# Graph layer with messages written to ranked places in eight tables and summed by a last stage

**Trace summary.** The page is one execution under the profiler, slowest core; times in us unless marked ns, Lnnn a source line. Parts: engine busy times, 40 slices in busy tenths (PEclk is TensorE's granted clock), DMA queues, the critical chain, the costliest instruction groups (busy, mean ns, idle before and its releaser), DMA issues. The chain is left out here.

```text
span 4238.4 us, 85839 instructions
## 1 busy us (share of the span) xinstructions
PE 3030.2 (71%) x18617; PEld 2264.5 (53%) x18617; DVE 2497.0 (59%) x14193; ACT 1872.7 (44%) x4874; POOL 2607.4 (62%) x1673
## 2 busy tenths in 40 slices
PE   0117777777777777777777777776777708999999
PEld 0015555556555555565555565555555505666666
DVE  1537777777777677777777777677777653111110
ACT  0006555565655655556566656565655500000000
POOL 0708888888888888888888888888878810000000
PEclk9757777777777777867777777777777658999999
DMA  4536666665666666666666666666666517676665
GB/s 43 146 93 102 94 93 94 96 96 95 96 91 94 95 94 97 96 93 95 94 97 95 96 95 96 89 95 97 96 94 94 69 54 293 247 284 250 254 260 210
DMA packets 628355, 515.46 MB, mean 122 GB/s; under 512 B 459450, under 2 KB 617747, under 8 KB 619476
## 3 DMA queue, kind: packets, MB, share of 16 engines
q1 hardware_dynamic: 330915, 420.22, 32.1%
q0 software_dynamic: 235456, 47.11, 24.7%
q10 hardware_dynamic: 61925, 47.34, 3.5%
HBM read 417.71 MB, written 96.70 MB: 121 GB/s over the span
## 5 line engine op out<-in xcount | busy, mean ns | idle before, releaser
L665 POOL DMA_INDIRECT msg_acc<-sums,target x1600 | 2520.9, 1576 | 598.7 <-issue 437.3
L728 PE MATMUL ps_rows<-window,dst_t 128*128 128x168 bf16 x4800 | 573.8, 300 | 478.2 <-DVE msg L973 477.3
L728 PEld LDWEIGHTS ps_rows<-window,dst_t 128*128 128x128 bf16 x4800 | 522.6, 127 | 560.7 <-issue 301.0
L1595 PE MATMUL ps_prop<-chunk,y_parts 125*96 125x504 fp8e4 (+1 forms) x3000 | 622.5, 367 | 0.0
L750 PE MATMUL ps_count<-code_hot,hi_hot 128*128 128x400 bf16 x1800 | 496.1, 392 | 172.6 <-ACT slab L831 172.6
L967 DVE TENSOR_SCALAR target<-firsts,trash 125x8 int32<-125x8 f32 x200 | 51.9, 260 | 841.9 <-DMA msg_acc<-sums,target 841.9
L738 PE MATMUL ps_sum<-msg,same 125*125 125x49 f32 x3200 | 518.7, 330 | 4.8 <-issue 4.8
L738 PEld LDWEIGHTS ps_sum<-msg,same 125*125 125x125 f32 x3200 | 511.6, 252 | 5.2 <-issue 5.2
L939 DVE TENSOR_SCALAR code_hot<-code_iota,code_in 128x400 bf16<-128x400 f16 x1800 | 502.5, 333 | 0.0
L814 ACT ACTIVATE gate<-ps_gate,adapt_cw,edge_cols 125x48 f32<-125x48 f32 x1600 | 496.8, 408 | 0.0
L1595 PEld LDWEIGHTS ps_prop<-chunk,y_parts 125*96 125x96 f16 x3000 | 361.4, 123 | 237.1
(11 more groups left out here) (186 smaller groups left out, 3352.2 us busy)
## 6 DMA issues: line engine op xcount, KB each, us to landing
chunk<-counts SPq DMA_DIRECT2D x55, 3150.0 KB, 10.0
dst_keys<-dst_rows SPq DMA_DIRECT2D x200, 250.0 KB
src_keys<-src_rows SPq DMA_DIRECT2D x200, 244.1 KB
hi_keys<-hi_rows SPq DMA_DIRECT2D x200, 244.1 KB
counts<-slab ACTq DMA_DIRECT2D x200, 200.0 KB
attr<-in_edge_attr_dram SPq DMA_DIRECT2D x200, 156.2 KB
msg_acc<-sums,target POOLq DMA_INDIRECT x1600
window<-node_parts SPq DMA_DIRECT2D x200, 126.0 KB
```

The lines of the kernel that those rows point to most:

```text
L665: p.indirect_dma_start(msg_acc[k], bass.IndirectOffsetOnAxis(ap=target[:, par, i:i + 1], axis=0), sums[:, par, i, :], None, compute_op=ALU ...
L728: m = t.matmul(ps_row[:, i // RB, GW * (i % RB):GW * (i % RB + 1)], dst_t[:, par, TE * i:TE * i + P], window[:, par, k, :], start=(k == 0) ...
L1595: m = t.matmul(ps[0:2 * H, n % BANKS, 0:w], y_parts[:, s % 2, j, :], source[:, :, j, :], start=(j == 0), stop=(j == LO - 1))
```

**Starting point.**

| | us |
|---|---|
| median of 3 runs | 4239.96 |
| profiled execution / its span | 4240.32 / 4238.4 |
| setup, to about | 205 |
| loop of 200 halves, about 205 to 3409 | 3204 |
| last GpSimd scatter issued at | 3407.08 |
| node stage, about 3413 to 3504 | 91 |
| the three sums of the tables, each 128 partitions less 3, 2450 fp32 elements | 2.71 each |
| propagation, to the end | about 734 |

**Reference program.**

```python
def _L0_gnn_ref(h, edge_index, edge_attr, distances, atom_z, node_mult, ...):
    src, dst = (edge_index[0], edge_index[1])
    gate = jax.nn.silu(edge_attr @ W1.T + b1) @ W2.T + b2
    ei, ej = emb[atom_z[src]], emb[atom_z[dst]]
    gate = gate + jnp.sum(ei * (ej @ adaptW.T), axis=-1, keepdims=True)
    cw = jnp.where(distances < CUTOFF, 0.5 * (jnp.cos(jnp.pi * distances / CUTOFF) + 1.0), 0.0)
    mj = node_mult[dst]
    msg = gate * h[dst] * (cw * mj)[:, None]
    agg = jax.ops.segment_sum(msg, src, num_segments=N)
    tot = jax.ops.segment_sum(mj, src, num_segments=N)
    agg = agg / jnp.clip(tot, 1e-08, None)[:, None]
    x = h + agg
    ...  # layer norm, gamma, beta

def _L1_gnn_ref(x, edge_index):   # self loops are added to row and col
    ...
    for _ in range(5):
        m = jax.ops.segment_sum(w[:, None] * h[row], col, num_segments=n)
        h = (1.0 - ALPHA) * m + ALPHA * x

h = jnp.maximum(_layernorm(x), 0.0)
x = x + _L0_gnn_ref(h, edge_index, edge_attr, ...)
h = jnp.maximum(_layernorm(x), 0.0)
x = x + _L1_gnn_ref(h, edge_index)
```

**Change tried.** The messages are no longer added up inside a tile. The source node is split as lo * 125 + hi with 50 values of lo; each tile position (stream) of a half has its own DRAM table with 640 rows for each lo. An edge gets the next free row of its bucket (`place` = lo * 640 + rank), found by matmuls on the one-hot of lo with a running count (`cum`), and its message is written there by an indirect DMA without an add; the hi of its source travels in column 50. After the loop a new stage reads the eight tables back in 100 units of 20 tiles of 128 rows, splits them into three bf16 parts (both subtractions on VectorE), and sums the rows of equal hi by matmul with one-hots built on VectorE (14 tiles) and ScalarE (6 tiles). The setup zeroes the eight tables and counts the buckets, so that a bucket of over 640 rows takes the other branch. The four loads and three sums of the node stage are gone. Within a half the ranks and types of the next half come right behind its rows, and rows, messages and gates go in bands of three tiles.

```diff
+MW = H + 2
+CAP = 5 * P
+TAB_ROWS = LO * CAP
-MTAB = 4
...
+    msg_tab = [nc.dram_tensor(f"msg_tab{c}", (TAB_ROWS + P, MW), F32).ap() for c in range(HT)]
...  # setup, ScalarE
-                    for t in msg_acc:
-                        a.dma_start(t.rearrange("(p r) f -> p (r f)", p=P), zeros[:, :]).then_inc(zeroed, 16)
                     root(a, 1)
+                    for table in msg_tab:
+                        for c, end in zero_pieces:
+                            a.dma_start(table[0:TAB_ROWS, :].rearrange("(p r) f -> p (r f)", p=P)[:, c:end],
+                                        zeros[:, 0:end - c]).then_inc(zeroed, 16)
...  # setup, TensorE, before the other order matmuls
+                    for j in range(LO):
+                        t.wait_ge(bucket_ready, j + 1)
+                        for n in range(4):
+                            m = t.matmul(ps_q[0:LO, 0:T // 4], one_column[:, LO - 1 - j:2 * LO - 1 - j],
+                                         in_bucket[:, j % 3, T // 4 * n:T // 4 * (n + 1)], start=(j == 0 and n == 0),
+                                         stop=(j == LO - 1 and n == 3))
+                        m.then_inc(bucket_mm, 1)
...  # setup, VectorE
+                    link(v.tensor_copy(lo_keys, lo_c[:, :]))
+                    for j in range(LO):
+                        if j >= 3:
+                            v.wait_ge(bucket_mm, j - 2)
+                        v.tensor_scalar(in_bucket[:, j % 3, :], lo_keys, float(j), None, ALU.is_equal
+                                        ).then_inc(bucket_ready, 1)
...  # node stage
-                    for i in range(MTAB):
-                        sp.dma_start(tabs[:, i, :], msg_acc[i][0:N, :].rearrange("(p j) f -> p (j f)", j=LO)
-                                     ).then_inc(tabs_in[i], 16)
...  # layer1_windows, SyncE, after the loop
+        for c in range(HT):
+            sp.wait_ge(scattered[c], NH * SCATTERS)
+        for u in range(UNITS):
+            if u >= RING:
+                sp.wait_ge(unit_mm, u - RING + 1)
+            j = u // 2
+            for n in range(HT // 2):
+                sp.dma_start(parts_in[:, u % RING, 0, n * TILES:(n + 1) * TILES, :].rearrange("p t f -> p (t f)"),
+                             msg_tab[u % 2 * (HT // 2) + n][j * CAP:(j + 1) * CAP, :].rearrange("(p t) f -> p (t f)", p=P)
+                             ).then_inc(unit_in[u % RING], 16)
...  # GpSimd
-        def scatter(h, par, first=False):
-            p.wait_ge(sum_sb, h + 2)
+        def scatter(h, par):
             p.wait_ge(target_ready, h + 1)
-            for i in range(HT):
-                k, turn = i % MTAB, i // MTAB
-                if turn or not first:
-                    p.wait_ge(added[k], h * ADDS + 16 * turn)
+            for g in BANDS:
+                p.wait_ge(msg_ready, h * NBAND + g + 1)
+                p.sem_inc(passed, 1)
+                for i in range(HT)[band(g)]:
+                    p.wait_ge(scattered[i], h * SCATTERS)
                     p.sem_inc(passed, 1)
-                p.indirect_dma_start(msg_acc[k], bass.IndirectOffsetOnAxis(ap=target[:, par, i:i + 1], axis=0),
-                                     sums[:, par, i, :], None, compute_op=ALU.add).then_inc(added[k], 16)
+                    p.indirect_dma_start(msg_tab[i], bass.IndirectOffsetOnAxis(ap=target[:, par, i:i + 1], axis=0),
+                                         msg[:, par, i, :], None).then_inc(scattered[i], 16)
...  # TensorE
-        def combine(b, par):
+        def rank(b, par):
             h = 2 * b + par
-            t.wait_ge(same_ready, h + 1)
-            t.wait_ge(msg_ready, h + 1)
-            t.wait_ge(sum_sb, h + 1)
-            for i in range(HT):
-                m = t.matmul(ps_sum[0:TE, (H + 1) * i:(H + 1) * (i + 1)], same[:, par, i, :], msg[:, par, i, :],
-                             start=True, stop=True)
-            m.then_inc(sum_mm, 1)
+            t.wait_ge(cum_ready, h)
+            t.wait_ge(lo_ready, h + 1)
+            out, hot = ps_rank[:, 0:HT * LO], lo_hot[:, par, :, :].rearrange("p j i -> p (j i)")
+            t.matmul(out, cap_row[:, :], stream_row[:, :, :].rearrange("o j i -> o (j i)"), start=True, stop=False)
+            t.matmul(out, one_row[:, :], cum[:, :], start=False, stop=False)
+            t.matmul(out, below[:, :], hot, start=False, stop=True).then_inc(rank_mm, 1)
+
+        def advance(b, par):
+            t.wait_ge(rank_read, 2 * b + par + 1)
+            out = ps_rank[:, 0:HT * LO]
+            t.matmul(out, one_row[:, :], cum[:, :], start=True, stop=False)
+            t.matmul(out, all_ones[:, :], lo_hot[:, par, :, :].rearrange("p j i -> p (j i)"), start=False, stop=True
+                     ).then_inc(ranked, 1)
...  # TensorE, a half
                 rows(b + par, 1 - par)
-            combine(b, par)
-            if soon or par == 0:
+                rank(b + par, 1 - par)
+                types(b + par, 1 - par)
                 gates(b + par, 1 - par)
...
             count_group(b, par, 2, soon)
-            if soon:
-                types(b + 1, par)
             count_group(b, par, 3, soon)
+            if soon or par == 0:
+                advance(b + par, 1 - par)
...  # TensorE, after the loop
+        for u in range(UNITS):
+            j, s = u // 2, u % 2
+            t.wait_ge(nodes_hot, u + 1)
+            t.wait_ge(last_nodes_hot, u + 1)
+            t.wait_ge(low_ready, u + 1)
+            if s == 0 and j >= 2:
+                t.wait_ge(agg_read, j - 1)
+            for i in range(UNIT):
+                part = parts_in[:, u % RING, :, i, :].bitcast(BF16).rearrange("p k (f two) -> p k f two", two=2)
+                m = t.matmul(ps_row[:, j % 2, 0:3 * (H + 1)].rearrange("p (k f) -> p k f", k=3),
+                             hot_nodes[:, u % RING, :, i] if i < WIDE else hot_last[:, u % RING, i - WIDE, :], part[:, :, 0:H + 1, 1], start=(s == 0 and i == 0),
+                             stop=(s == 1 and i == UNIT - 1))
+            m.then_inc(unit_mm, 1)
...  # VectorE, the loop
-                m = v.scalar_tensor_tensor(same[:, par, i, :], src_keys[:, par, TE * i:TE * i + TE],
-                                           src_c[:, bass.ds(h * HT + i, 1)], tri[0:TE, :], ALU.is_equal,
-                                           ALU.mult, accum_out=count[:, par, i:i + 1])
...
-                m = v.scalar_tensor_tensor(junk_lo[:, i, :], free_idx[0:TE, 0:LO], lo_c[:, bass.ds(h * HT + i, 1)],
-                                           ps_z[0:TE, LO * i:LO * i + LO], ALU.is_equal, ALU.mult,
-                                           accum_out=ztype[:, par, i:i + 1])
+            v.tensor_tensor(z_at[:, :, :], ps_z[0:TE, 0:HT * LO].rearrange("p (i j) -> p i j", i=HT),
+                            lo_hot[:, par, :, :].rearrange("p j i -> p i j"), ALU.mult).then_inc(z_read, 1)
+            v.wait_ge(z_read, h + 1)
+            v.tensor_reduce(ztype[:, par, :], z_at[:, :, :], AX.X, ALU.add).then_inc(z_picked, 1)
...  # places(): the same two steps on ps_rank, behind the last code_rows
+            v.tensor_tensor(rank_at[:, :, :], ps_rank[0:TE, 0:HT * LO].rearrange("p (j i) -> p i j", i=HT),
+                            lo_hot[:, par, :, :].rearrange("p j i -> p i j"), ALU.mult).then_inc(rank_read, 1)
...
+            v.tensor_reduce(place[:, par, :], rank_at[:, :, :], AX.X, ALU.add).then_inc(placed, 1)
...  # VectorE, after the loop
+        for u in range(UNITS):
+            j, s = u // 2, u % 2
+            v.wait_ge(unit_in[u % RING], 64 * (u // RING) + 64)
+            if u >= RING:
+                v.wait_ge(low_ready, u - RING + 1)
+                v.wait_ge(unit_mm, u - RING + 1)
+            whole, rest, low = (parts_in[:, u % RING, k, :, :].rearrange("p t f -> p (t f)") for k in range(3))
+            v.tensor_tensor(rest, whole, upper(whole), ALU.subtract).then_inc(rest_ready, 1)
+            v.wait_ge(keys_sb, u + 1)
+            v.tensor_tensor(hot_nodes[:, u % RING, :, :], node_iota_t[:, :, :],
+                            unit_keys[:, u % RING, :].unsqueeze(1).to_broadcast([P, P, WIDE]), ALU.is_equal
+                            ).then_inc(nodes_hot, 1)
+            v.wait_ge(rest_ready, u + 1)
+            v.tensor_tensor(low, rest, upper(rest), ALU.subtract).then_inc(low_ready, 1)
+            if s == 1 and j >= 1:
+                collect(j - 1)
```

More of the change, by code:

```diff
@@ L192, in build @@
                                                             sem("sined"))
-            zeroed = sem("zeroed")
+            zeroed, bucket_ready, bucket_mm = sem("zeroed"), sem("bucket_ready"), sem("bucket_mm")
+            zero_cols = ACC_ROWS // P * (H + 1)
+            zero_pieces = [(c, min(c + zero_cols, TAB_ROWS // P * MW)) for c in range(0, TAB_ROWS // P * MW, zero_cols)]
             rows_of = (src_c, dst_c, hi_c)
@@ L425, in _ @@
                         some = slice(j, j + LO // 2)
```

(96 more changed lines are left out.)

314 lines of the change are left out of this document (188 added, 126 removed).

**After the run.** Change in run time: +0.84%.

After the change the kernel takes 4279.87 us (median of 5 runs, 4261.65 to 4283.15), against 4239.5 us before in the same job. The ratio is 1.0084, with a 95% interval of 1.0056 to 1.0111: slower by 0.8%.

What follows compares the result with a forecast made beforehand. GpSimd's scatter-adds were taken to bound the loop before, TensorE and its hand-overs after. Sum: 4240 - 700 (loop) + 175 (setup) + 430 (last stage) - 25 (old loads and sums) = 4120 us, range 3930 to 4430.

Steps and rivals of the forecast that it cites:

- GpSimd sets the pace before, with eight scatter-adds: Steady loop before the change: eight scatter-adds of 1.575 us plus gaps fill 14.8 us of a 15.4 us period.
- A plain indirect write costs 1.05 to 1.39 us: Loop's message writes: each costs GpSimd what a gather did, plus 0.3 us, so 11 to 13.5 us per half.
- strongest case for the other side: Loop: a plain write costs GpSimd as much as the add, the loop loses only 240 us, ending at 4580 us.
- TensorE and its hand-overs then set a period of about 12.3 us: Loop after the change: TensorE and its hand-overs with ScalarE and VectorE set each half, about 12.3 us.
- Two products and two reductions of 400 elements: Loop: new work of the change, forecast to add about 2 us per half.
- What the old work on VectorE had cost: Loop: work taken away per half, building same at 2.9 us and the picks of junk_lo at 2.2 us.
- The loop loses about 700 us: Whole loop: 200 halves at about 12.3 us against 16.0 us on average save about 700 us.
- Setup plus 175 us: Setup: zeroing 51.2 MB adds 140 us, mostly exposed, and 50 bucket counts about 45 us; put down as plus 175 us.
- the 50 bucket counts: Setup: counts ahead of the zeroing cost about 45 us more of VectorE and TensorE.
- Last stage plus 430 us, less 25: Last stage: 100 units of about 4.3 us add 430 us; dropped old table loads and sums give back 25 us.
- loads through a ring of three: Last stage: 512 KB per unit to load, with 3.5 us of VectorE work, makes about 4.3 us per unit.

**Why the prediction was wrong.**

The prediction said 4120 us, 3930 to 4430; measured 4279.87 us, inside the range but on the other side of no change. The main cause of the measured outcome: the new fixed stages cost 422 us (setup 101.8, last stage with the node stage 320.2), and the loop gave back only 400 us, because each half waits for a running count that ScalarE copies too late. With this copy put ahead of ScalarE's last one-hots and nothing else changed, the kernel took 3985.5 us, 6% below the kernel before.

- **"GpSimd sets the pace before, with eight scatter-adds": right.** With the add put back into the changed kernel, a scatter took 1.577 us in place of 0.981, a half 15.0 us, and the kernel 4582.9 us. (Eight times 1.575 + 0.30 would be 15.0 us; the 14.8 us of the prediction come with the mean gap of the trace, 0.27 us.)
- **"A plain indirect write costs 1.05 to 1.39 us": right in kind, a little high.** It took 0.981 us with the same 0.30 us gap: 10.3 us for eight, so GpSimd no longer binds. The strongest case for the other side (the write as dear as the add, 4580 us) was not what happened. That the kernel with the add put back came out at 4582.9 us is luck: its loop lost 80 us against the kernel before and not 240, and its fixed stages cost 422 us and not 580.
- **"TensorE and its hand-overs then set a period of about 12.3 us": this step failed.** The half took 13.4 us in the steady part and 13.6 on average. The 12.3 us were given without a chain of waits, and I did not follow who makes the running count that the new rank matmuls need. ScalarE copied it behind 3.4 us of one-hots; TensorE stood 1.6 us per half for it (2.05 us in the half looked at) with gates and transposes queued behind; ScalarE then waited 3.1 us for the transposes, and VectorE 2.5 us for the ranks. With the copy early the half fell to 12.0 us. That is close to the 12.3 forecast, but not by its reason: VectorE was then the busier, 10.4 of the 12.0 us against TensorE's 9.7, and its work was mis-sized on both sides. Two products and two reductions of 400 elements took 2 x 0.87 + 2 x 0.57 = 2.9 us, where about 2 were put down, and the one-hot of 0.36 us was left out. What the old work on VectorE had cost was read too high: its records overlap, so that their durations can't be added up. In the kernel before:

```profile
2005.44 0.34 DVE L918 SCALAR_TENSOR_TENSOR same<-src_keys,edge_cols,tri 125x125 f32<-125x125 int16 x1
2005.71 0.08 DVE L918 DVE_READ_ACCUMULATOR same<-src_keys,edge_cols,tri 125x1 f32 x1
2005.71 0.34 DVE L918 SCALAR_TENSOR_TENSOR same<-src_keys,edge_cols,tri 125x125 f32<-125x125 int16 x1
```

One such instruction follows the other after 0.27 us, so eight of them take 2.2 us and not 2.9; those that picked types follow each other after 0.19 us, 1.5 us and not 2.2. VectorE's busy time per half went from 11.0 to 10.4 us only.
- **"The loop loses about 700 us": measured 400.** Of the difference, 80 us are a misread border (the setup before ended at 285 us, not 205, so the loop's old average was 15.6 us and not 16.0) and 260 us the 1.3 us per half above 12.3; some 40 us went the other way, as 3.7 us x 200 = 740 us had been rounded to 700.
- **"Setup plus 175 us": the mechanism right, the size too large.** It was 101.8 us. Zeros went out at about 400 GB/s, with the queues full to about 325 us; the 50 bucket counts, put down at 45 us, moved VectorE's last cast of the setup only from 228 to 242 us. (Four stores of 1225 KB in 14 us, from which the rate was taken, are 358 GB/s and not 370.) The Trainium skill, "DMA: Bandwidth & Descriptors", section "Specifications", gives 435 GB/s as the fabric ceiling and about 358 GB/s as the HBM limit of a core; the 398 to 405 GB/s at a DMA share of 1.0 in this trace lie under the first and above the second.
- **"Last stage plus 430 us, less 25": the size too large, the binding resource wrong.** Net it was 320 us. A unit took 3.48 us (348.1 / 100), not 4.3. VectorE's work in it, put down at 3.5 us (its three terms add up to 3.3), was 3.35 us, and filled 335 of the 348 us; the 0.8 us more for loads through a ring of three did not come (20 us of waiting in all).
- **Both subtractions on VectorE: right where they are.** The prediction did not weigh this. With the second one on GpSimd the kernel took 4306.8 us (ratio 1.0168, 1.0134 to 1.0201, against 1.0084, 1.0056 to 1.0111, with both on VectorE), and the loads of the stage were issued over 382.6 us instead of 338.3.

Three terms thus missed by more than 70 us and partly cancelled: the loop by some 300 us one way, setup and last stage by 73 and 85 us the other. The chances were too sure for it: 0.63 for faster rested on a period for which no chain of waits had been drawn through the new semaphores.

What stays open: why the early copy stopped at 12.0 us and not 11.5. Its trace shows VectorE waiting 1.2 us per half for the ranks and 10.4 us busy, which together are most of the half. TensorE is at clock 0.50 in some halves between ranks and transposes and at 1.00 in others (4.0 against 2.6 us for the stretch), and VectorE's wait for the ranks was 1.61 us in a half of the first kind and 0.70 us in one of the second; no run took work from VectorE or changed the clock alone. From 1000 to 2500 us the mean granted clock rose from 0.75 before the change to 0.85 after it, and what that gave the loop was not separated. Making one of VectorE's products twice in each half gave 4329 us once and about 4396 us three times, which doesn't settle it. How the exposed zeros divide from the bucket counts was read from the timeline alone.

**What to carry to other kernels.**

When a bottleneck is removed, don't take the sum of the next engine's work as the new period: walk each new semaphore once around, engine by engine in queue order, for a small instruction that is queued behind a long one (here a 0.48 us copy behind 3.4 us of one-hots, at 294 us for the kernel). Price fixed stages of a new data layout (zeroing, reading back) by bytes over the measured rate and by the busiest engine's work per unit, and check stage borders by the first and last issue before dividing by the number of iterations. Where two engines waited for each other, the fix that worked here was at the late producer; the one reordering of the queue in between that was tried only moved the wait (4347.8 us, a half of 13.9 us).

**What was not expected of the hardware.**

- An indirect scatter of 128 rows took GpSimd 1.577 us with an add and 0.981 us without, other things equal.
- An fp32 subtraction of 128 x 1000 elements took 2.635 us on GpSimd against 1.191 us on VectorE, and VectorE's own subtraction went from 1.192 to 2.015 us in the kernel in which GpSimd did the other one. The Trainium skill, "SBUF — State Buffer", section "SBUF: two separate sides", says that VectorE and GpSimd share a port pair as an exclusive lock, which either a VectorE instruction with two SBUF inputs or a GpSimd instruction that reads SBUF holds for its whole length, the other fully blocked. The order of time agrees for the two subtractions:

```profile
3277.21 2.03 DVE L1142 TENSOR_TENSOR parts_in<-parts_in 128x1000 f32<-128x1000 f32 x1 [0.73 <-DMA parts_in<-msg_tab]
...
3279.32 2.64 POOL L756 TENSOR_TENSOR parts_in<-parts_in 128x1000 f32<-128x1000 f32 x1 [1.14 <-DVE parts_in L1142]
...
3280.77 2.25 DVE L1142 TENSOR_TENSOR parts_in<-parts_in 128x1000 f32<-128x1000 f32 x1 [0.29 <-DMA parts_in<-msg_tab]
```

VectorE's second subtraction begins inside GpSimd's, which ends at 3281.96, and ends 1.06 us behind it, where it takes 1.19 us when GpSimd is idle. How long GpSimd's takes with VectorE idle no run here shows.
- VectorE's product of 400 elements took 0.87 us from PSUM with the strided one-hot, and its comparison of 400 bf16 elements from SBUF 0.36 us.
- With the copy early, TensorE's first rank matmul took 0.51 us in one half and 0.34 us in another, and its eight gate matmuls 1.98 and 1.09 us, at a granted clock of 0.50 and 1.00 (the levels 1.2 and 2.4 GHz). Halves 12 us apart in a steady loop ran at different levels; the mean from 1000 to 2500 us is 0.85. Ahead of its rows TensorE had waited 2.24 us in the half with the low clock and 0.83 us in the other.
